# Gated cross-attention and quantised feed-forward on one core: a new order of the first two batches, of the loads and of every engine's list

## The chip, the core and the metric

The kernel runs on one core of a Trainium2 chip. The metric is the device time of one execution in microseconds. The engines of the core are PE (TensorE), DVE (VectorE), ACT (ScalarE), POOL (GpSimd) and SP (SyncE, which here only starts transfers); transfers run on 16 DMA engines.

## What is computed

Eight batches of 256 rows of 512 numbers. First attention of the normalised x on the context (16 heads of 32, causal, the context is both keys and values), then a feed-forward layer whose input and hidden values are rounded to integers row by row and whose weights are only signs with one scale:

```python
x = x + tanh(g_xattn) * mha(layernorm(x), ctx, ctx)       # 8 x 256 x 512, 16 heads, causal
x = x + tanh(g_ffn) * ffn(layernorm(x))
def bit_linear(x, w, b, dim_in):
    x_q = activation_quant(simple_rms_norm(x, dim_in))    # round(x * 127 / rowmax), clipped, / scale
    w_q = sign(w) * mean(abs(w))
    return einsum('bsd,od->bso', x_q, w_q) + b
ffn(x) = bit_linear(gelu(bit_linear(x, w1, b1, 512)), w2, b2, 2048)
```

## The kernel before, in words

The code is written engine by engine. Each engine has a list of small steps, and the order of the list is the order of the work on that engine; steps of different engines meet only in semaphores. So the order by hand in these five lists sets everything. n counts batches of attention, f batches of feed-forward, p the eight pairs of heads of a batch, g its four groups of four heads.

**Sources.** DVE takes mean and variance of x (`stats1`, L1244 to L1251), POOL the power -1/2 (`norm1` on POOL, L432), DVE the normalised xn (`norm1`, L1259). q and k are split into a high and a low half-precision part: ACT writes the high parts (`q_high` L680, `k_high` L691), DVE the low ones (`q_low` L1266, `k_low` L1310) into q_src and k_src. The scale of k comes from its largest element: `k_largest` (DVE, L1274, needs v loaded), `spread_k` (PE, L886), `k_largest_all` (DVE, L1282), `k_scales`. A fixed part of the sources is filled once by POOL: memsets and affine selects (L435 to L442), signalled by src_made.

**Transposes.** SP starts the transfers in order: `turn_qk(n, half)` (L319) transposes the sources of eight heads into q_stack and k_stack, four transposes for a half. On the same queue stand `load_x`, `load_v`, `place_b1`, `move_h` (transposes of the hidden values, L356) and `store`.

**Attention.** For every pair PE makes `scores(n, p)` (L904 to L909) in the two PSUM banks of ps_s[1]; DVE takes the row maxima (`row_max`, L1319), which frees the banks for the next pair. After eight pairs `split_max` (DVE), `turn_max` (PE, L916) and `spread_max` (DVE, L1337, L1340) put the maxima into q_stack, and PE makes the scores again, transposed and with the maximum subtracted (`shifted`, L932 and L933, in the two banks of ps_s[0]). ACT takes `exp` (L737), POOL zeroes the masked part (`mask_probs`, L533), PE multiplies with v (`times_v`, L947), ACT copies out (`keep_oT`, L746), PE turns back (`turn_back`, L961), DVE divides (`scale_att`), POOL adds the residual (`add_residual`, L544).

**Weights.** Eight pieces of 1 MB through four buffers (`load_weights`, started by ACT, L643); ACT takes signs (`sign_weights`, L651) and sums of absolute values (`sum_weights`, L658), DVE the sums of the last two pieces. PE's `sum_w2` (L1045) needs all eight signed.

**Feed-forward.** `y_stats` to `y_round` on DVE, `split_dq` and `gain_of_y` on POOL; PE `turn_dq`, `turn_y`, eight `up` steps (L1016, L1018), ACT `gelu` and `square`, DVE `largest_h` (L1409), POOL `rms_gain` and `rms_limit`, rounding by DVE (first half, L1417) and POOL (second half), transposes by SP, PE `down` (L1035), DVE `finish`.

The lists have a start (batches 0 and 1, scores of batch 2), a loop over n = 2 to 7 with f = n - 2, and an end (f = 6 and 7). What a wait looks like:

```python
if p:
    pe.wait_ge(scores_used, PAIRS * n + p)        # scores: the pair before has been read
...
dve.wait_ge(v_loaded[n % 2], 16 * (n // 2 + 1))   # k_largest
...
act.wait_ge(x_loaded[0], 16)                      # ahead of the first weights
act.wait_ge(v_loaded[0], 16)
```

## Time and profile before

| | us |
|---|---|
| median of 3 runs | 367.59 (366.02 to 367.81) |
| the profiled execution, its time | 368.0 |
| its span, first to last instruction | 366.3 |
| PE busy | 292.6 (80%) |
| DVE busy | 275.4 (75%) |
| ACT busy | 242.1 (66%) |
| POOL busy | 202.7 (55%) |
| mean granted clock of PE | 0.972 of full speed |

The page gives one execution. A busy time is the sum of an engine's instructions; an idle time in square brackets stands just ahead of an instruction and is put down to what ended it. The span is cut into forty slices on the page; each digit is a busy share in tenths. The chain of waits is followed back from the last instruction.

### The profile page before, as it was taken

The page shows a single profiled execution, that of the slowest core. Times are in us where ns is not written, and L with a number is a line of the kernel's source. Part 1 is how long each engine was busy: PE and PEld are TensorE (multiplying, and loading weights), DVE is VectorE, ACT ScalarE, POOL GpSimd, SP SyncE. Part 2 cuts the span into 40 slices and gives each one's busy share as a digit, 9 for nine tenths or more (in the row PEclk, how much of TensorE's full clock was granted, in tenths as well). Part 3 has the DMA queues.
Part 4 walks back from the last instruction along what each step waited for, and adds up shares of the span by engine and source line. Part 5 has one row for each costly group of instructions (what it writes and reads, how often), then busy time and mean ns, then how long its engine had stood idle before and what let it go on. Part 6 is the DMA issues. An engine that isn't in the chain of part 4 may idle for free.

```text
span 366.3 us, 6067 instructions
## 1 busy us (share of the span) xinstructions
PE 292.6 (80%) x1996; PEld 164.5 (45%) x1996; DVE 275.4 (75%) x518; ACT 242.1 (66%) x348; POOL 202.7 (55%) x383
## 2 busy tenths in 40 slices
PE   0005519848989799799979997999799999989996
PEld 0002216525644465356635662566256644544442
DVE  5275727897899968999899989898967695466651
ACT  1652847934978578677867785868587388757840
POOL 5430102453534567647765776468555856777680
PEclk9999999987999699999999998999899999999999
DMA  4879995099279111992199209930993041260366
GB/s 146 342 144 235 350 215 92 2 233 251 93 143 204 29 29 30 205 226 59 22 203 232 65 14 195 217 94 2 176 147 80 2 88 30 57 88 0 60 143 172
DMA packets 112622, 46.84 MB, mean 128 GB/s; under 512 B 103760, under 2 KB 103760, under 8 KB 112080
## 3 DMA queue, kind: packets, MB, share of 16 engines
q1 hardware_dynamic: 109904, 38.07, 50.8%
q10 hardware_dynamic: 2688, 8.39, 6.9%
q8 instruction: 16, 0.26, 0.3%
q14 instruction: 14, 0.11, 0.1%
HBM read 17.05 MB, written 4.19 MB: 58 GB/s over the span
## 4 chain that ended last, share of the span: by engine, by line
PE 47%; DVE 20%; DMA 10%; issue 7%; SPq 7%; POOL 5%; ACT 3%; POOLq 0%; DVEq 0%; ACTq 0%
PE ps_f L1035 9%; PE ps_q L947 9%; PE ps_f L1016 7%; DMA v_in<-in_ctx 6%; SPq L319 6%; DVE neg_max L1319 5%; PE ps_s L1035 4%; PE ps_s L932 4%; PE ps_s L909 3%; PE ps_s L906 3%; PE ps_f L961 3%; DVE k_src L1310 3%; DVE q_src L1266 3%; DMA q_stack<-q_src 2%; PE ps_s L904 2%
## 5 line engine op out<-in xcount | busy, mean ns | idle before, releaser
L533 POOL TENSOR_SCALAR_AFFINE_SELECT pT<-pT 128x256 f32<-128x256 f32 x128 | 51.0, 424 | 59.9 <-ACT pT L737 58.1
L1319 DVE TENSOR_REDUCE neg_max<-ps_s 128x6 f32<-128x768 f32 x64 | 61.0, 953 | 30.5 <-PE ps_s L909 30.1
L737 ACT ACTIVATE pT<-ps_s,exp_scale 128x768 f32<-128x768 f32 x64 | 57.6, 900 | 39.4 <-PE ps_s L933 38.4
L1016 PE MATMUL ps_f<-w_sign,yT 128*128 128x512 f16 x256 | 68.4, 391 | 2.0 <-DVE att L1351 0.9
L719 ACT ACTIVATE h<-ps_f,dq_y 128x512 f32<-128x512 f32 x64 | 43.0, 685 | 21.9 <-PE ps_f L1018 21.1
L947 PE MATMUL ps_q<-pT,v_aug 128*64 128x256 f32 (+1 forms) x512 | 55.7, 348 | 0.9 <-POOL pT L533 0.9
L904 PE MATMUL ps_s<-k_stack,q_stack 96*128 96x128 f16 x128 | 30.4, 237 | 23.2 <-DVE neg_max L1319 14.1
L1035 PE MATMUL ps_f<-w_sign,hT 128*128 128x512 f16 x192 | 45.2, 379 | 0.0
L947 PEld LDWEIGHTS ps_q<-pT,v_aug 128*64 128x64 f32 x512 | 32.6, 142 | 21.3 <-issue 9.1
L1409 DVE TENSOR_REDUCE amax_h<-h 128x1 f32<-128x1024 f32 x32 | 38.6, 1213 | 4.4 <-ACT h L719 4.2
L1016 PEld LDWEIGHTS ps_f<-w_sign,yT 128*128 128x128 f16 x256 | 23.8, 100 | 34.6 <-ACT h L719 6.8
L909 PE MATMUL ps_s<-mask,ident_b 128*128 128x256 bf16 x128 | 38.8, 303 | 0.0
L906 PE MATMUL ps_s<-k_stack,q_stack 96*128 96x256 f16 x128 | 38.5, 301 | 0.0
L544 POOL TENSOR_TENSOR x_mid<-x_in,att 128x256 f32<-128x256 f32 x32 | 26.9, 841 | 19.8 <-DVE att L1351 19.2
L746 ACT ACTIVATE oT<-ps_q 128x256 f32<-128x256 f32 x64 | 24.1, 381 | 16.2 <-PE ps_q L947 16.2
L729 ACT ACTIVATE junk<-h 128x1024 bf16<-128x1024 f32 x32 | 33.5, 1049 | 0.3
L932 PE MATMUL ps_s<-q_stack,k_stack 128*128 128x256 f16 x128 | 30.3, 290 | 3.4 <-DVE q_stack L1340 1.9
L904 PEld LDWEIGHTS ps_s<-k_stack,q_stack 96*128 96x128 f16 x128 | 13.5, 105 | 33.9 <-DVE neg_max L1319 18.2
L1035 PEld LDWEIGHTS ps_f<-w_sign,hT 128*128 128x128 f16 x192 | 18.5, 98 | 19.0
L933 PE MATMUL ps_s<-q_stack,k_stack 128*128 128x128 f16 x128 | 26.3, 229 | 0.0
L1018 PE MATMUL ps_f<-b_parts,dq_partsT 128*128 128x512 bf16 x64 | 24.8, 387 | 0.0
L886 PE MATMUL ps_s<-ident_f,k_amax 128*128 128x128 f32 x8 | 2.8, 344 | 27.0 <-DMA k_stack<-k_src 19.0
(128 smaller groups left out, 564.7 us busy)
## 6 DMA issues: line engine op xcount, KB each, us to landing
x_in<-in_x SPq DMA_DIRECT2D x8, 512.0 KB, 4.0
v_in<-in_ctx SPq DMA_DIRECT2D x8, 512.0 KB, 5.3
out_y<-y_out SPq DMA_DIRECT2D x16, 256.0 KB, 2.3
h<-in_w1T ACTq DMA_DIRECT2D x2, 1024.0 KB, 11.6
h<-in_w2T ACTq DMA_DIRECT2D x2, 1024.0 KB, 9.7
h_int<-in_w1T ACTq DMA_DIRECT2D x1, 1024.0 KB, 6.0
hT<-in_w1T ACTq DMA_DIRECT2D x1, 1024.0 KB, 8.1
h_int<-in_w2T ACTq DMA_DIRECT2D x1, 1024.0 KB, 6.8
```

What stands on the lines that cost most here:

```text
L533: last = pool.affine_select(out=diag, in_=diag, pattern=[[0, 2], [1, P]], compare_op=ALU.is_ge, fill=0.0, base=0, channel_multiplier=-1)
L719: act.activation(h[t][:, part * 512:(part + 1) * 512], ps_f[k % 2][:, :], ACT.Gelu, scale=dq_y[f % 2][:, t:t + 1]).then_inc(gelu_done, 1)
L737: act.activation(pT[p % 4][:], ps_s[0][:, :, 0:CAUSAL], ACT.Exp, scale=exp_scale[n % 2][:]).then_inc(exp_done, 1)
L904: pe.matmul(s[:, 0:P], q[:, 0:P], k[:, 0:P], start=True, stop=False, skip_group_check=True)
L906: pe.matmul(s[:, P:CAUSAL], q[:, P:S], k[:, 0:S], start=False, stop=False, skip_group_check=True)
L909: last = pe.matmul(diag, ident_b[:], mask[:, None, :].to_broadcast((P, 2, P)), start=False, stop=True, skip_group_check=True)
L932: pe.matmul(s[:, 0:S], k[:, 0:P], q[:, 0:S], start=True, stop=True)
L947: last = pe.matmul(ps_q[p % 2][2 * HD * j:2 * HD * (j + 1), 0, queries], v_aug[:, k, 2 * p + j, :], pT[p % 4][:, j, keys], start=k == 0, s ...
L1016: pe.matmul(ps_f[k % 2][:, :], yT[:, c, t, :], w1_sign[:, c, cols], start=c == 0, stop=False)
L1035: last = pe.matmul(bank, hT[t][:, i, :], w2_sign[:, i, :], start=False, stop=i == NI - 1)
L1319: dve.tensor_reduce(neg_max[:, :, 2 * p:2 * p + 2].rearrange("p s h -> p h s"), ps_s[1][:, :, 0:CAUSAL].rearrange("p h (s k) -> p h s k", ...
L1409: dve.tensor_reduce(amax_h[:, t, half:half + 1], h[t][:, cols], AX.X, ALU.max, apply_absolute_value=True).then_inc(amax_h_ready, 1)
```

## The change

Four things are done together.

1. In batch 0 the scores of even pairs go to ps_s[1] as before and those of odd pairs to ps_s[0]; a pair waits for the maximum of the pair two before it. `spread_k(1)` moves from pair 0 to pair 2.
2. SP starts the loads of x and v of batch 1 right behind those of batch 0, ahead of the four small loads. ACT's first weight piece waits for batch 1's loads, the second and third piece are started after `q_high(1)`.
3. POOL fills the sources (`make_src`) ahead of its first `norm1`; the other constants come after it, and the fills of v_aug, b1_parts and dq_partsT after `norm1(1)`.
4. The lists of all engines are in another order, in the start, in the loop and at the end.

```diff
@@ SP
             load_x(0)
             load_v(0)
+            load_x(1)
+            load_v(1)
             sp.dma_start(gates[:, 0:1], g_xattn.to_broadcast((P, 1))).then_inc(small_loaded, 16)
...
-            load_x(1)
-            load_v(1)
@@ POOL
+            make_src()
+            norm1(0)
+            make_consts()
+            norm1(1)
+            clear()
             copy_v(0)
             mask_probs(0, 0)
+            norm1(2)
...
@@ ACT
-                if piece == 2:
+                if piece == 0:
+                    act.wait_ge(x_loaded[1], 16)
+                    act.wait_ge(v_loaded[1], 16)
+                elif piece == 2:
                     act.wait_ge(k_stacked[0][1], STACKED)
...
-            act.wait_ge(x_loaded[0], 16)
-            act.wait_ge(v_loaded[0], 16)
-            load_weights(0)
-            load_weights(1)
...
+            load_weights(0)
             q_high(0)
             k_high(0)
+            tanh()
             take_weights(0)
+            q_high(1)
+            load_weights(1)
+            load_weights(2)
+            k_high(1)
             take_weights(1)
...
@@ PE
-                if p:
+                bank = ps_s[0] if n == 0 and p % 2 else ps_s[1]
+                if n == 0:
+                    if p == 0:
+                        pe.wait_ge(consts_made, 5)
+                    elif p >= 2:
+                        pe.wait_ge(scores_used, p - 1)
+                elif p:
                     pe.wait_ge(scores_used, PAIRS * n + p)
...
-                if n + 1 < B and p == (KEYS_AT if n else 0):
+                if n + 1 < B and p == KEYS_AT:
                     spread_k(n + 1)
...
                 turn_y(f, 0)
+                if f == 0:
+                    sum_w2()
                 turn_y(f, 1)
                 up(f, 0)
-                if f == 0:
-                    sum_w2()
                 up(f, 1)
-                turn_max(n)
                 up(f, 2)
                 up(f, 3)
+                turn_max(n)
@@ POOL, in the loop
+                mask_probs(n, 3)
+                rms_limit(f, 1)
                 mask_probs(n, 4)
-                split_dq(n - 1)
-                add_residual(n, 0)
-                rms_gain(f, 1)
+                add_b2(f)
                 mask_probs(n, 5)
```

The orders at three places, as the programs list them (x2 is two alike in a row).

DVE at the very start, before: from the largest element of v(0) (k_amax) to the first row maxima (neg_max).

```order
L1274 TENSOR_REDUCE k_amax<-v_in 128x1
L1259 TENSOR_SCALAR xn<-x_in,mv_q,rstd_q 128x512 x2
...
L1297 TENSOR_SCALAR k_scale<-k_pow 128x1
L1274 TENSOR_REDUCE k_amax<-v_in 128x1
L1266 TENSOR_TENSOR q_src<-xn,q_src 128x16x32 x2
L1310 SCALAR_TENSOR_TENSOR k_src<-v_in,k_scale,k_src 128x16x32 x2
L1244 BN_STATS bn_q<-x_in 128x6 x2
```

The same place now:

```order
L1299 TENSOR_REDUCE k_amax<-v_in 128x1
L1284 TENSOR_SCALAR xn<-x_in,mv_q,rstd_q 128x512 x2
...
L1322 TENSOR_SCALAR k_scale<-k_pow 128x1
L1291 TENSOR_TENSOR q_src<-xn,q_src 128x16x32 x2
L1335 SCALAR_TENSOR_TENSOR k_src<-v_in,k_scale,k_src 128x16x32 x2
L1269 BN_STATS bn_q<-x_in 128x6 x2
...
L1299 TENSOR_REDUCE k_amax<-v_in 128x1
```

The second k_amax, which reads v(1), stood ahead of the low parts of batch 0 and now stands behind them and behind the statistics of x(1).

PE in a pass of the loop (f = 1), before: the `up` steps (four products of w1, one of the bias) and turn_max (max_hl).

```order
L1016 MATMUL ps_f<-w_sign,yT 128x512 x4
L1018 MATMUL ps_f<-b_parts,dq_partsT 128x512
L1016 MATMUL ps_f<-w_sign,yT 128x512 x4
L1018 MATMUL ps_f<-b_parts,dq_partsT 128x512
L916 MATMUL ps_s<-ident_h,max_hl 32x128 x2
L1016 MATMUL ps_f<-w_sign,yT 128x512 x4
```

The same place now:

```order
L1041 MATMUL ps_f<-w_sign,yT 128x512 x4
L1043 MATMUL ps_f<-b_parts,dq_partsT 128x512
L1041 MATMUL ps_f<-w_sign,yT 128x512 x4
L1043 MATMUL ps_f<-b_parts,dq_partsT 128x512
L941 MATMUL ps_s<-ident_h,max_hl 32x128 x2
L1041 MATMUL ps_f<-w_sign,yT 128x512 x4
```

Ahead of turn_max there are now four `up` steps (the last two of them are shown) where there were two.

DVE in a pass (f = 1), before: the largest of h (amax_h), of v (k_amax), the maxima of the next batch (neg_max) and the rounding of h (h_int).

```order
L1409 TENSOR_REDUCE amax_h<-h 128x1
L1274 TENSOR_REDUCE k_amax<-v_in 128x1
L1319 TENSOR_REDUCE neg_max<-ps_s 128x2x3
L1417 TENSOR_SCALAR h_int<-h,qs_h 128x1024
L1319 TENSOR_REDUCE neg_max<-ps_s 128x2x3
```

The same place now:

```order
L1435 TENSOR_REDUCE amax_h<-h 128x1 x2
L1330 TENSOR_SCALAR exp_scale<-k_pow 128x1
L1345 TENSOR_REDUCE neg_max<-ps_s 128x2x3
L1443 TENSOR_SCALAR h_int<-h,qs_h 128x1024
L1299 TENSOR_REDUCE k_amax<-v_in 128x1
L1345 TENSOR_REDUCE neg_max<-ps_s 128x2x3
```

The largest of v, which needs a load, has moved behind the first maximum of the next batch and the rounding.

## Rows read from the trace of the kernel before

**Rows 1.** The page, 40 slices of 9.16 us: DMA engines' busy share in tenths.
```profile
DMA  4879995099279111992199209930993041260366
```

**Rows 2.** Chain of waits, whole run (start us, us, what).
```profile
4.34 12.98 DMA v_in<-in_ctx
```

**Rows 3.** Timeline of PE (start, us, line, operation, [idle before <-releaser]).
```profile
27.07 0.31 PE L904 MATMUL ps_s<-k_stack,q_stack 96*128 96x128 f16 x1
...
48.33 0.40 PE L932 MATMUL ps_s<-q_stack,k_stack 128*128 128x256 f16 x1 [0.84 <-DVE q_stack L1340]
...
54.40 0.27 PE L904 MATMUL ps_s<-k_stack,q_stack 96*128 96x128 f16 x1 [5.25 <-issue]
```

**Rows 4.** Stretches: busy of PE, PEld, DVE, ACT, POOL; clock, DMA share, GB/s.
```profile
28.66:48.33 19.67, 9.11 (x44) 4.65 (x45) 13.75 (x30) 12.23 (x10) 1.79 (x2) 1.00 1.03 275
...
54.40:104.07 49.67, 39.73 (x323) 25.23 (x323) 40.63 (x90) 35.12 (x46) 20.67 (x46) 0.93 0.58 130
...
104.07:143.56 39.49, 36.57 (x249) 21.35 (x248) 34.45 (x63) 27.94 (x42) 23.41 (x44) 0.91 0.46 89
...
143.56:180.71 37.15, 33.64 (x249) 19.66 (x248) 33.46 (x64) 27.36 (x41) 24.59 (x46) 1.00 0.63 129
...
104.07:366.30 262.23, 241.03 (x1619) 133.18 (x1618) 205.87 (x374) 179.87 (x278) 167.42 (x309) 0.97 0.52 104
```

**Rows 5.** Timeline of PE in the loop.
```profile
186.90 0.28 PE L916 MATMUL ps_s<-ident_h,max_hl 128*32 128x128 f16 x2 [2.17 <-DVE max_hl L1332]
...
188.21 1.03 PE L1016 MATMUL ps_f<-w_sign,yT 128*128 128x512 f16 x4
...
197.15 0.23 PE L904 MATMUL ps_s<-k_stack,q_stack 96*128 96x128 f16 x1 [0.56 <-DVE neg_max L1319]
...
292.76 0.28 PE L974 MATMUL ps_q<-ident_b,dq_parts 128*9 128x128 bf16 x2
```

**Rows 6.** Timeline of DVE, first 45 us.
```profile
17.35 1.22 DVE L1274 TENSOR_REDUCE k_amax<-v_in 128x1 f32<-128x1024 f32 x1 [6.89 <-DMA v_in<-in_ctx]
...
18.49 1.28 DVE L1266 TENSOR_TENSOR q_src<-xn,q_src 128x512 f16<-128x512 f32 x2
...
19.69 1.41 DVE L1310 SCALAR_TENSOR_TENSOR k_src<-v_in,k_scale,k_src 128x512 f16<-128x512 f32 x2
...
23.61 2.84 DVE L1259 TENSOR_SCALAR xn<-x_in,mv_q,rstd_q 128x512 f32<-128x512 f32 x2 [0.83 <-POOL rstd_q L432]
...
40.83 0.96 DVE L1319 TENSOR_REDUCE neg_max<-ps_s 128x6 f32<-128x768 f32 x1 [1.34 <-PE ps_s L909]
```

**Rows 7.** Timeline of SP's queue.
```profile
19.25 2.70 SPq L319 DMA_TRANSPOSE q_stack<-q_src  x2
```

**Rows 8.** Stretches at the start, columns as in rows 4.
```profile
2.00:4.00 2.00, 0.00 (x0) 0.00 (x0) 0.00 (x0) 0.00 (x0) 1.43 (x7) 1.00 0.97 311
4.00:6.00 2.00, 0.00 (x0) 0.00 (x0) 1.62 (x6) 0.00 (x0) 0.00 (x0) 1.00 0.58 213
```

**Rows 9.** Timeline of ACT and its queue, first 20 us.
```profile
5.72 2.00 ACTq L643 DMA_DIRECT2D h<-in_w1T  x2
...
7.75 1.28 ACT L671 ACT_TABLE_LOAD   x1 [7.75 <-issue]
...
11.35 1.99 ACT L680 ACTIVATE q_src<-xn 128x1024 f16<-128x1024 f32 x2
...
13.24 2.17 ACT L691 ACTIVATE k_src<-v_in,k_scale 128x1024 f16<-128x1024 f32 x2
...
17.99 1.89 ACT L658 ACTIVATE junk<-h 128x2048 bf16<-128x2048 f32 x1
```

**Rows 10.** Timeline: a fill on POOL, and norm1(2) on DVE.
```profile
23.52 1.80 POOL L445 MEMSET b_parts<- 128x2048 bf16 x1
...
57.63 1.14 DVE L1259 TENSOR_SCALAR xn<-x_in,mv_q,rstd_q 128x512 f32<-128x512 f32 x2
```

**Rows 11.** The page, DMA issues (KB each, median us to landing).
```profile
h<-in_w1T ACTq DMA_DIRECT2D x2, 1024.0 KB, 11.6
```

More of the change, by code:

```diff
@@ new lines, in make_consts @@
+            def make_consts():
+                for m in (ident_b, ident_h):
+                    order.link(pool.memset(m[:], 0.0))
+                    pool.affine_select(out=m[:], in_=m[:], pattern=[[-1, P]],
+                                       compare_op=ALU.not_equal, fill=1.0, base=0,
+                                       channel_multiplier=1).then_inc(consts_made, 1)
+                order.link(pool.memset(mask[:], 0.0))
+                pool.affine_select(out=mask[:], in_=mask[:], pattern=[[-1, P]], compare_op=ALU.is_ge,
+                                   fill=MASKED, base=0, channel_multiplier=1).then_inc(consts_made, 1)
+                order.link(pool.memset(minus_one[:], -1.0))
+                pool.memset(ones_f[:], 1.0).then_inc(consts_made, 1)
@@ L566, in _ @@
             mask_probs(1, 3)
+            gain_of_y(0)
+            norm1(3)
+            mask_probs(1, 4)
+            mask_probs(1, 5)
+            split_dq(0)
             add_residual(1, 0)
-            split_dq(0)
-            mask_probs(1, 4)
-            norm1(3)
-            mask_probs(1, 5)
             mask_probs(1, 6)
@@ L579, in _ @@
                 f = n - 2
+                gain_of_y(n - 1)
                 copy_v(n)
-                gain_of_y(n - 1)
-                add_b2(f)
+                split_dq(n - 1)
                 rms_gain(f, 0)
@@ L585, in _ @@
                 mask_probs(n, 0)
-                rms_back(f, 0)
+                round_h(f, 0)
                 mask_probs(n, 1)
@@ L1084, in _ @@
-            turn_back(0, 2)
-            scores(1, 4)
             shifted(0, 6)
-            turn_back(0, 3)
             scores(1, 5)
             times_v(0, 4)
+            turn_back(0, 2)
+            turn_back(0, 3)
             scores(1, 6)
-            times_v(0, 5)
             shifted(0, 7)
             scores(1, 7)
+            turn_back(0, 4)
+            times_v(0, 5)
             times_v(0, 6)
-            turn_back(0, 4)
+            turn_max(1)
+            times_v(0, 7)
+            shifted(1, 0)
@@ L1096, in _ @@
             turn_back(0, 5)
-            times_v(0, 7)
+            shifted(1, 1)
             turn_back(0, 6)
             turn_back(0, 7)
-            turn_max(1)
+            scores(2, 0)
+            shifted(1, 2)
             total_mag(0)
-            shifted(1, 0)
-            scores(2, 0)
-            shifted(1, 1)
+            scores(2, 1)
+            shifted(1, 3)
             times_v(1, 0)
-            shifted(1, 2)
+            shifted(1, 4)
             times_v(1, 1)
-            shifted(1, 3)
+            times_v(1, 2)
@@ L1209, in _ @@
             up(6, 6)
-            turn_dq(7)
+            turn_y(7, 0)
             up(6, 7)
@@ L1213, in _ @@
             down(5, 1, 1)
-            turn_y(7, 0)
+            turn_dq(7)
             turn_y(7, 1)
@@ L1315, in row_max @@
                 for p in pairs:
+                    bank = ps_s[0] if n == 0 and p % 2 else ps_s[1]
                     dve.wait_ge(scores_ready, PAIRS * n + p + 1)
@@ L1476, in _ @@
             k_scales(0)
-            k_largest(1)
             q_low(0)
```

367 lines of the change are left out of this document (180 added, 187 removed).

## The prediction

> **What bounds the kernel now.** I read the page first, then the chain of waits, then the timeline of each engine up to 60 us, then the busy time of the stretches between landmarks. On the page the DMA engines are at nine tenths or more in most slices from 9 to 60 us [rows 1], and the chain of waits begins with 12.98 us in one load of v [rows 2]. The landmarks are on PE: batch 0's first scores at 27.07, its first shifted pair at 48.33, batch 1's first scores at 54.40 [rows 3], the loop's first pass (turn_dq(0)) at 104.07, its second at 143.56, its last (n = 7) at 292.76 [rows 4, 5]. The run has two halves of different kind. Up to 54.40 PE waits for transposes that wait for DVE, and DVE waits for loads and for one pair of PSUM banks. From 104.07 PE is busy 241.03 of 262.23 us [rows 4]: a new order can win 21.2 us there at the very most, and a whole pass (37.15 us) holds 33.64 of PE and 33.46 of DVE, so neither engine has much to give.
>
> **The start, up to batch 0's scores.** Before, q_low(0) stands behind k_largest(1), which sits idle 6.89 us for v(1), and begins at 18.49 [rows 6]; the transposes begin at 19.25 [rows 7]. Now k_largest(1) comes after k_low(0). What sets q_low(0) next is ACT, whose first act is to wait for x(1) and v(1). The first pair of loads (1 MB) kept the DMA engines busy for about 2 x 0.97 + 2 x 0.58 = 3.1 us and was through at about 5.2 [rows 8]; the second pair, right behind it and ahead of the small loads, is through at about 8.3 (estimate). One weight issue takes 1.0 us (2.00 for two) and the table load 1.28 [rows 9]: q_high(0) starts at 8.4 + 1.0 + 1.28 = 10.7, where it was 11.35. POOL now clears the sources ahead of norm1(0), which makes xn(0) later by about half a us; that hides behind the 10.7 and costs its half us if the loads come early. q_low's first half follows the first half of q_high (1.99 for two): 10.7 + 1.0 + 0.64 = 12.4, and the first transpose goes out there instead of at 19.25. The four of a half take 1.35 us each [rows 7]; k_low ends at 12.7 + 2.17 + 0.7 = 15.6 and keeps pace. Scores begin 7.8 us behind the first issue, as before (27.07 - 19.25): at 20.2. **6.9 us gained**, bounds 4 (second pair 3 us late) and 7.5 (ACT free at once).
>
> **Batch 0's scores.** Before, a pair takes 0.96 us of DVE and 1.34 in which DVE waits for PE to refill the only pair of banks, 2.30 in all [rows 6]; from the first maximum (28.66) to the first shifted pair it is 19.67 us, 13.75 of them DVE [rows 4]. With two pairs of banks PE fills one while DVE reads the other, and DVE becomes the bound. It is free for the first maximum at 21.4: k_low ended at 21.1 and norm1(1) at 26.45 before, 5.35 us with 0.83 of wait for POOL that k_largest(1) (1.22) now covers, so 15.6 + 5.35 - 0.83 + 1.22 [rows 6]. The first maximum follows the scores by 1.6 as before, at 21.8. Then DVE's 13.75, less stats1(2) (about 1.7, which now comes after the batch), make 12.0; I add 1.0 of wait for the second half of the transposes (issued until 12.4 + 8 x 1.35 = 23.2) and 1.5 for the turn of the maxima on PE and small waits. The first shifted pair comes at 36.3 instead of 48.33: **12.0 us gained so far**.
>
> **Batch 1's transposes.** Before, PE then idles 5.25 us [rows 3] while they queue with weights and with x(2), v(2). Now two weight pieces still go out at about 25, x(2) and v(2) at 24. DMA work from 12.4 on: sixteen transposes at 1.35 = 21.6 and four portions of 1 MB at 2.5 to 3.1 = 10 to 12.4; less the last half (5.4) it ends at 38.6 to 41. I take 39.5 for scores(1, 0): **14.9 us gained**, bounds 10 (the old wait after the shifted pair, and 4 us more) and 17.
>
> **From there to the loop.** 49.67 us, with DVE at 40.63 and PE at 39.73 [rows 4]; the same work follows in another order. For a gain: DVE idles 9.0 us, of which half could go. For a loss: ACT has more weight passes left (1.89 us each for a sign or a sum [rows 9]), three of the sums now stand between exps, and turn_qk(2, 1) stands on SP behind load_x(3), which waits for all of batch 0's residuals. I take the same length and 0.4 lost: turn_dq(0) at 89.6, **14.5 us gained**; bounds 9 (three sums on the path, 5.7) and 19 (half of the 9.0).
>
> **The loop.** In a pass, turn_max(n) makes PE wait 2.17 us for split_max on DVE; it now stands two `up` steps later, each 1.03 us for its matmuls and a little for the bias [rows 5], so this wait goes unless split_max is late too. scores(n + 1, 1) waits 0.56 for a maximum that stood behind k_largest and its load; maximum and round_h now stand ahead of it, so that goes. What is late next is DVE: 33.46 us in a pass, which no order reduces, beside PE's 33.64. Two engines that feed each other so closely will still lose some 1.5 us: I take 35.1. The four passes from 143.56 to 292.76 go from 149.2 to 140.4: **8.8 us gained**; bounds 0 (the wait only changes place) and 14.6 (PE's 33.64 and no wait). The first pass, 39.49 us with PE at 36.57 and a mean granted clock of 0.91 [rows 4], part of it at 1.2 instead of 2.4 GHz, keeps its two weight sums on DVE: 37.2, **2.3 gained**, bounds 0 and 4. From 292.76 on PE hardly waits: **1.0 gained**, bounds -1 and 2. On POOL add_b2(f) now stands ahead of mask_probs(n, 5), whose product PE needs; split_dq and rms_gain left that place, so I cost it at nothing; without that cover it would be some 1.8 us a pass by POOL's nearest long row [rows 10].
>
> **Sum.** 14.5 + 2.3 + 8.8 + 1.0 = 26.6; the span of 366.3 becomes 339.7; with the 1.7 us between that span and its run's 368.0, 341.4. The median of the runs is 367.59, 0.4 below that run: **341 us**.
>
> **Where a rule speaks against the change.** norm1(1) on DVE took 2.84 us [rows 6] beside POOL's fill of b1_parts (1.80), and the same step took 1.14 with POOL idle [rows 10]. Now the fill of v_aug, equally long, follows norm1(1)'s power on POOL as well. I take 2.84; if each of its two halves stands behind a fill, it is 1.14 + 2 x 1.80 = 4.7, and the sum 343.3. The Trainium skill, page "SBUF — State Buffer", section "Who interferes with whom", says that GpSimd and a VectorE instruction in a two-port mode take a shared port pair by turns, each for its whole instruction. By that rule it is the 4.7; the trace agrees in kind (2.84 beside a fill, 1.14 without), not in size.
>
> **Rivals.**
> (A) The forecast: 341, its own range 334 to 349.
> (B) The loop keeps its period: with DVE at 33.46 of 37.15, a wait removed on PE comes back at the next maximum. For it: DVE seldom waits there now; against it: PE's two waits have one place each. Only the 14.5 stays: 353.5.
> (C) Two pairs of banks don't do what they say: the second half of the transposes, or PE, spaces the pairs as before, and the stretch keeps its 19.67 less 1.7 = 18.0, 3.5 more than my 14.5: 345. Against it: the 1.34 of wait follows every maximum.
> (D) Nobody waits after 89.6: 14.5 + 21.2 = 35.7 gained, 332.
> (E) The fills hold norm1(1), as worked out above: 343.
> (F) Slower: sum_w2 now stands ahead of up(0, 0) on PE and needs all eight weight pieces signed, while only one piece is loaded before batch 0's transposes. If the six pieces from the third on go strictly one after the other, each 11.6 us to land [rows 11] and 1.89 each for sign and sum, the last sign ends at 26 + 6 x 15.4 = 118 instead of 89.6, and the run takes 370. It decides only if sign_weights(7) ends later than about 116. Against it: the second and third piece go out together, before either is worked on.
>
> **How the numbers follow.** A 0.52, B 0.18, C 0.10, D 0.10, E 0.05, F 0.05. About 0.5% (1.8 us) is what a measurement of this kernel can tell from no change. All but F are faster by far more; 0.03 goes to the ground between B and F. A's 334 to 349 holds C and E too; for 8 in 10 it must reach towards B and D and take in the bounds of the start: 328 to 356.
>
> **What would show it.** Right: q_src's first subtraction at about 12 us, batch 0's maxima without 1.34 of wait before each, scores(1, 0) near 39.5, turn_dq(0) near 90, no wait before turn_max, passes of about 35 us. Wrong: passes of 37 with a new wait for a maximum or a mask (B); pairs still 2.3 apart (C); PE waiting ahead of the sum of w2 (F); over 5 us of wait for batch 1's transposes, which would put turn_dq(0) near 95.

## The result and the profile after

The kernel takes 357.49 us (median of 4 runs, 355.81 to 357.90); the kernel before, run beside it, 366.99. The ratio is 0.9733, with a 95% interval of 0.9691 to 0.9776: about 9.5 us faster. The forecast was 341, in a range of 328 to 356. The profiled execution took 357.42 us with a span of 355.7. Executions of one kernel differ by some us; a median is over all of them, a ratio leaves out those that are more than 1.5% above the kernel's fastest, and where a profiled execution lies far from its kernel's median its time is given.

Against the profiled run of before (368.0) 10.6 us were gained: 6.4 up to the loop, 0.6 in its first pass, 5.2 in the next four, and 1.6 were lost after that. The landmarks on PE, from its timeline (start, us, line, operation, idle before and its releaser), which answer to [rows 3]:

```profile
21.30 0.27 PE L929 MATMUL ps_s<-k_stack,q_stack 96*128 96x128 f16 x1 [13.34 <-DMA k_stack<-k_src]
...
25.60 0.47 PE L905 MATMUL ps_s<-ident_f,k_amax 128*128 128x128 f32 x1 [2.01 <-DVE neg_max L1345]
...
38.04 0.40 PE L957 MATMUL ps_s<-q_stack,k_stack 128*128 128x256 f16 x1 [0.84 <-DVE q_stack L1366]
49.85 0.27 PE L929 MATMUL ps_s<-k_stack,q_stack 96*128 96x128 f16 x1 [10.99 <-issue]
```

Batch 0's scores start at 21.30 (before 27.07), its first shifted pair at 38.04 (48.33): 10.3 us ahead. Then PE stands idle for 10.99 us, and batch 1's scores come at 49.85, only 4.6 us ahead of 54.40. What it waits for stands in SP's queue, the transposes (answering to [rows 7]), and beside it in ACT's queue, the weight loads (start, us from the first issue to the last one's end):

```profile
19.28 2.70 SPq L319 DMA_TRANSPOSE q_stack<-q_src  x2
22.02 2.72 SPq L319 DMA_TRANSPOSE k_stack<-k_src  x2
...
32.54 2.83 SPq L319 DMA_TRANSPOSE q_stack<-q_src  x2
35.53 11.33 SPq L319 DMA_TRANSPOSE k_stack<-k_src  x2
```
```profile
24.73 0.39 ACTq L661 DMA_DIRECT2D h<-in_w1T  x1
26.64 0.33 ACTq L661 DMA_DIRECT2D h_int<-in_w1T  x1
34.80 0.34 ACTq L661 DMA_DIRECT2D hT<-in_w1T  x1
```

Two transposes take 2.7 us, but the two that start at 35.53 take 11.33: weight piece 3, 1 MB, was issued at 34.80 (into hT, which serves as its buffer). In stretches of 2 us (busy of PE, PEld, DVE, ACT, POOL; clock, DMA engines' busy share, GB/s):

```profile
34.00:36.00 2.00, 0.00 (x0) 0.00 (x0) 2.00 (x3) 2.00 (x4) 0.00 (x0) 1.00 1.21 259
36.00:38.00 2.00, 0.39 (x2) 0.13 (x2) 1.41 (x8) 1.69 (x1) 0.00 (x0) 1.00 1.55 109
38.00:40.00 2.00, 0.82 (x4) 0.39 (x4) 1.97 (x4) 1.10 (x2) 0.12 (x1) 1.00 1.74 65
40.00:42.00 2.00, 0.00 (x0) 0.00 (x0) 0.99 (x4) 1.69 (x2) 1.33 (x3) 1.00 1.18 78
42.00:44.00 2.00, 0.00 (x0) 0.00 (x0) 0.00 (x0) 0.00 (x0) 0.00 (x0) 1.00 0.30 42
```

From 36 to 42 us the engines count as busy and move 65 to 109 GB/s; a busy DMA share alone would have looked like full use. From 42 to 44 us they are mostly idle (a share of 0.30), though neither the load nor the transposes are through.

On DVE and POOL, up to the first maximum (answering to [rows 6, 10]):

```profile
19.50 5.18 DVE L1284 TENSOR_SCALAR xn<-x_in,mv_q,rstd_q 128x512 f32<-128x512 f32 x2
24.61 1.80 DVE L1345 TENSOR_REDUCE neg_max<-ps_s 128x6 f32<-128x768 f32 x2
```
```profile
19.20 1.80 POOL L454 MEMSET v_aug<- 128x2048 f32 x1
20.95 1.80 POOL L455 MEMSET b_parts<- 128x2048 bf16 x1
22.69 0.31 POOL L456 MEMSET dq_partsT<- 128x256 bf16 x1
22.95 0.20 POOL L457 MEMSET offset<- 128x128 f16 x1
23.25 1.16 POOL L467 TENSOR_SCALAR v_aug<-v_in,tanhs 128x1024 f32<-128x1024 f32 x1
```

norm1(1) took 5.18 us, from 19.50 to 24.68, beside the two fills and the three short steps that POOL takes right behind them (until 24.41): rival E, and more than its 4.7. Behind it the maxima come two in 1.80 us, without the wait of 1.34: the two pairs of banks do what they were to do.

The loop (stretches, columns as above; before in [rows 4]; the first is the first pass, then three of the four passes):

```profile
97.69:136.62 38.93, 35.24 (x249) 20.27 (x248) 34.86 (x65) 29.43 (x45) 23.28 (x45) 0.96 0.55 104
136.62:172.76 36.14, 34.48 (x248) 19.39 (x248) 33.60 (x64) 26.90 (x41) 25.47 (x46) 1.00 0.64 132
172.76:208.96 36.20, 34.47 (x249) 19.37 (x248) 33.66 (x64) 26.90 (x41) 25.55 (x46) 1.00 0.63 131
208.96:245.16 36.20, 34.49 (x249) 19.34 (x248) 33.58 (x64) 26.91 (x41) 25.53 (x46) 1.00 0.69 131
```

A pass is 36.2 us, not 35.1. The wait of 2.17 before turn_max is gone; PE waits 1.63 us in all between 172.76 and 208.96, but its busy time has risen from 33.64 to 34.47. DVE's largest wait in a pass is one on POOL:

```profile
188.33 0.75 DVE L1443 TENSOR_SCALAR h_int<-h,qs_h 128x1024 f16<-128x1024 f32 x1 [1.28 <-POOLq L490]
```

### The profile page after: what moved, and what is told of

Same layout as the page of the kernel before. It is cut to its first block, busy times and chain, and to the rows that moved or that the text cites. A ratio compares the mean times of both kernels' runs of the same rounds, so it can differ in the third digit from the quotient of the medians.

```text
span 355.7 us, 6069 instructions
## 1 busy us (share of the span) xinstructions
PE 290.1 (82%) x1996; PEld 162.3 (46%) x1996; DVE 276.3 (78%) x518; ACT 239.8 (67%) x348; POOL 207.5 (58%) x383
## 4 chain that ended last, share of the span: by engine, by line
DVE 37%; PE 31%; POOL 10%; issue 10%; DMA 6%; ACT 4%; SPq 1%; ACTq 0%; POOLq 0%; DVEq 0%
DVE neg_max L1345 8%; PE ps_q L972 6%; PE ps_f L1060 5%; PE ps_s L1060 4%; DMA q_stack<-q_src 4%; PE ps_f L1041 3%; DVE k_src L1335 3%; DVE q_src L1291 2%; DVE bn_y L1386 2%; PE ps_s L957 2%; POOL pT L543 2%; DMA v_in<-in_ctx 2%; DVE amax_y L1402 2%; PE ps_s L934 2%; PE ps_s L931 2%
## 5 line engine op out<-in xcount | busy, mean ns | idle before, releaser
L543 POOL TENSOR_SCALAR_AFFINE_SELECT pT<-pT 128x256 f32<-128x256 f32 x128 | 54.6, 451 | 53.5 <-ACT pT L753 50.1
L1345 DVE TENSOR_REDUCE neg_max<-ps_s 128x6 f32<-128x768 f32 x64 | 60.6, 950 | 20.6 <-PE ps_s L934 20.2
L1041 PE MATMUL ps_f<-w_sign,yT 128*128 128x512 f16 x256 | 65.9, 380 | 3.0 <-ACT h L735 1.9
L972 PE MATMUL ps_q<-pT,v_aug 128*64 128x256 f32 (+1 forms) x512 | 57.0, 347 | 1.9 <-POOL pT L543 1.7
L735 ACT ACTIVATE h<-ps_f,dq_y 128x512 f32<-128x512 f32 x64 | 42.5, 683 | 11.2 <-PE ps_f L1043 10.2
L554 POOL TENSOR_TENSOR x_mid<-x_in,att 128x256 f32<-128x256 f32 x32 | 28.3, 902 | 7.5 <-DVE att L1377 7.1
L958 PE MATMUL ps_s<-q_stack,k_stack 128*128 128x128 f16 x128 | 25.8, 227 | 0.0
L1443 DVE TENSOR_SCALAR h_int<-h,qs_h 128x1024 f16<-128x1024 f32 x16 | 12.4, 773 | 16.1 <-POOLq L490 16.1
## 6 DMA issues: line engine op xcount, KB each, us to landing
hT<-in_w1T ACTq DMA_DIRECT2D x1, 1024.0 KB, 13.5
```

What stands on the lines that cost most here:

```text
L543: last = pool.affine_select(out=diag, in_=diag, pattern=[[0, 2], [1, P]], compare_op=ALU.is_ge, fill=0.0, base=0, channel_multiplier=-1)
L735: act.activation(h[t][:, part * 512:(part + 1) * 512], ps_f[k % 2][:, :], ACT.Gelu, scale=dq_y[f % 2][:, t:t + 1]).then_inc(gelu_done, 1)
L972: last = pe.matmul(ps_q[p % 2][2 * HD * j:2 * HD * (j + 1), 0, queries], v_aug[:, k, 2 * p + j, :], pT[p % 4][:, j, keys], start=k == 0, s ...
L1041: pe.matmul(ps_f[k % 2][:, :], yT[:, c, t, :], w1_sign[:, c, cols], start=c == 0, stop=False)
L1345: dve.tensor_reduce(neg_max[:, :, 2 * p:2 * p + 2].rearrange("p s h -> p h s"), bank[:, :, 0:CAUSAL].rearrange("p h (s k) -> p h s k", k=P ...
```

## The experiments

The landmarks of the profiled executions, and the times. The kernel before was run anew beside each group of kernels (e1 to e4, e5 to e8, e9 to e12, e13c to e15, e16 and e17), with medians of 366.6 to 368.8, so kernels of different groups are compared by the ratio.

| kernel | median, us | ratio to before, 95% | first shifted pair | scores(1,0) | turn_dq(0) |
|---|---|---|---|---|---|
| before | 366.99 | | 48.33 | 54.40 | 104.07 |
| the change | 357.49 | 0.9733 (0.9691 to 0.9776) | 38.04 | 49.85 | 97.69 |
| e1_w3_early | 350.71 | 0.9544 (0.9500 to 0.9587) | 38.08 | 42.28 | 90.10 |
| e2_w3_late (profiled: 356.11) | 353.14 | 0.9584 (0.9512 to 0.9657) | 41.92 | 44.94 | 97.20 |
| e3_fills_first | 353.30 | 0.9620 (0.9581 to 0.9660) | 38.31 | 44.63 | 93.25 |
| e4_old_loop (profiled: 357.43) | 359.48 | 0.9792 (0.9732 to 0.9851) | 38.28 | 43.80 | 92.67 |
| e5_one_bank | 355.59 | 0.9699 (0.9646 to 0.9753) | 44.56 | 47.54 | 95.39 |
| e6_w0_late (profiled: 356.59) | 351.33 | 0.9559 (0.9492 to 0.9626) | 45.00 | 48.23 | 96.99 |
| e7_f32_joined | 350.91 | 0.9582 (0.9522 to 0.9643) | 39.76 | 43.45 | 90.87 |
| e8_old_tail | 349.37 | 0.9527 (0.9477 to 0.9577) | 38.60 | 43.29 | 91.05 |
| e9_fill_wait | 349.09 | 0.9465 (0.9413 to 0.9518) | 37.76 | 42.77 | 90.31 |
| e10_fill_joined | 346.00 | 0.9421 (0.9377 to 0.9466) | 37.72 | 42.46 | 89.88 |
| e11_w0_early (profiled: 347.05) | 349.99 | 0.9526 (0.9490 to 0.9561) | 38.50 | 42.10 | 89.99 |
| e12_start | 352.99 | 0.9594 (0.9538 to 0.9650) | 39.17 | 42.35 | 96.48 |
| e13c_fills | 347.60 | 0.9451 (0.9383 to 0.9519) | 38.80 | 42.29 | 90.64 |
| e13_w1_wait | 346.37 | 0.9416 (0.9344 to 0.9489) | 35.30 | 42.30 | 89.53 |
| e14_loads_apart | 351.43 | 0.9548 (0.9478 to 0.9619) | 36.50 | 39.92 | 97.34 |
| e15_apart_early | 349.62 | 0.9423 (0.9317 to 0.9529) | 35.38 | 38.56 | 96.28 |
| e16_second_half | 348.46 | 0.9422 (0.9355 to 0.9490) | 35.27 | 38.72 | 94.63 |
| e17_second_early (profiled: 347.33) | 345.04 | 0.9321 (0.9243 to 0.9399) | 34.49 | 37.90 | 91.64 |

### Is it the load of piece 3 beside the transposes?

e1 issues weight piece 3 right behind piece 2, e2 twelve us later, behind exp(0, 1). The edit of e1:

```diff
             load_weights(2)
+            load_weights(3)
             k_high(1)
             take_weights(1)
             sign_weights(2)
-            load_weights(3)
             exp(0, 0)
```

> The changed kernel with one step moved on ACT: the load of weight piece 3 is started right behind that of piece 2 (at about 27 us) instead of at 34.80, 0.7 us ahead of batch 1's k transposes. Theory 1 (that load and the transposes, started together, slow each other): the k transposes' issue falls from 11.33 us to some 3, scores(1, 0) comes at 40 to 42 instead of 49.85, and the run gains 4 to 9 us: 349 to 353. Theory 2 (the sum of the work that is queued by then, four portions and sixteen transposes, is what makes them wait, whichever comes first): scores(1, 0) stays within 2 us of 49.85 and the time within 2 us of 357.5.

> The changed kernel with the load of weight piece 3 behind exp(0, 1) on ACT, which runs only after batch 1's first scores, and its sign behind exp(0, 5). Theory 1: as with the early load, scores(1, 0) at 40 to 42, since nothing collides; some of it may be lost again in the second half of the transposes, which then meets the load: 350 to 355. Theory 2: one portion less ahead of the transposes is worth 2.5 to 3 us, scores(1, 0) at about 47, time 354 to 356. Theory 3 (the transposes are slow by themselves there, from source or target): scores(1, 0) stays at 49.85.

In e1 piece 3 goes out at 28.96; batch 1's first four transposes take 4.86 and 2.63 us, scores(1,0) come at 42.28 instead of 49.85, and the run is 6.8 us shorter (ratio 0.9544 against 0.9733, intervals apart). In e2, whose nearest load went out 4 us ahead of them, the four take 2.61 and 2.60. So it is the load beside them that makes the transposes long. How long varies: in e3 and e4 below, which have piece 3 in the place that it has in the change (issued at 35.48 and 34.00), the two k transposes took 5.73 and 5.59 us, not 11.33, and the load landed after 6.3 and 6.2 us, not 13.5. About 5.5 us can be the two transposes and the load in turn (2.7 and 2.5 to 3.1); what doubles it in the change's execution no run shows. e1's run is 2.6 us shorter than that of e3, run beside it (the intervals just overlap). Both e1 and e2 leave scores(1,0) behind the 39.5 of the prediction: in e1 the transposes begin only at 32.58, when DVE has made their source; in e2 (44.94) the second half of batch 0's transposes was late, piece 2, which waits for them, going out at 32.44.

### The fills

e3 has POOL clear v_aug and the others ahead of its step of norm1(1), so that they don't fall beside DVE's:

```diff
             make_consts()
-            norm1(1)
             clear()
+            norm1(1)
             copy_v(0)
```

> The changed kernel with POOL's fills of v_aug and b1_parts ahead of its norm1(1), where POOL stands idle from 9.8 to 18.5 us, so that none runs beside norm1(1) on DVE. If the fills hold DVE (5.18 us for two halves now), norm1(1) falls to about 1.0 and batch 0's first maximum comes at about 22.4 instead of 24.61; the first shifted pair at about 35 to 36 instead of 38.04. If batch 1's transposes then still collide with the load of piece 3, the time gains 0 to 3 us only (354 to 358); if the start is a plain chain, 4 us (353.5). If DVE is held by something else, norm1(1) stays above 4 us.

norm1(1) on DVE fell from 5.18 to 1.67 us. The first shifted pair did not move (38.31): PE now waited 3.38 us ahead of scores(0, 4) for the second half of batch 0's transposes. They had been in time only because norm1(1) was slow; why, the last group of experiments shows. The run is still shorter than the change's (ratio 0.9620 against 0.9733, intervals apart): scores(1,0) came at 44.63, with 5.73 us for the two k transposes, as said above.

### The two pairs of banks

e5 has e1's lists and batch 0's scores in one pair of banks again:

```diff
-                bank = ps_s[0] if n == 0 and p % 2 else ps_s[1]
+                bank = ps_s[1]
...
-                    elif p >= 2:
-                        pe.wait_ge(scores_used, p - 1)
+                    else:
+                        pe.wait_ge(scores_used, p)
```

> The lists of e1_w3_early (350.7 us; first maximum 23.8, first shifted pair 38.1, batch 1's first scores 42.3, turn_dq(0) 90.0), but batch 0's scores go back to one pair of banks. Theory 1 (the two bank pairs are what took the wait off each maximum): the 1.34 us of DVE's wait returns behind each of the seven later maxima wherever no other DVE work fills it, some 3.7 us in all, so the first shifted pair comes at about 41.8, batch 1's transposes begin about 2.6 us later, turn_dq(0) lies 2.6 to 3.7 us later and the run takes about 354. Theory 2 (the transposes of batch 1 set the end of the start anyway): the first shifted pair is as late, but turn_dq(0) moves by less than 1 us and the run takes 351.

The first shifted pair came at 44.56, 6.5 us later than in e1 (expected 3.7); turn_dq(0) 5.3 later, the run 4.9 longer. PE's waits for each maximum came back, as in

```profile
34.51 0.29 PE L929 MATMUL ps_s<-k_stack,q_stack 96*128 96x128 f16 x1 [1.05 <-DVE neg_max L1345]
36.81 0.29 PE L929 MATMUL ps_s<-k_stack,q_stack 96*128 96x128 f16 x1 [1.05 <-DVE neg_max L1345]
39.11 0.29 PE L929 MATMUL ps_s<-k_stack,q_stack 96*128 96x128 f16 x1 [1.05 <-DVE neg_max L1345]
```

one pair in 2.30 us, just as before. The banks were worth what the prediction took them for, and more.

### The loop and the end

e4 has the start of the change with the loop and the end of the kernel before; e8 has e1's lists with only what follows the loop from the kernel before.

> The changed kernel's start with the loop and the end of the kernel before, on all engines. If the gain of the change is 6.4 us of the start, 5.8 us of the loop and -1.6 us of the end, as the two traces read, this loses 4.2 us: 361 to 362.5, with the waits of 2.17 us before turn_max back. If the loop's gain is only the start's gain passed on differently, it stays at 357 to 358.5.

> The lists of e1_w3_early, but what follows the loop (the last two feed-forwards) goes by the lists of the kernel before on every engine. Theory 1 (the new lists behind the loop lose the time): from turn_dq(6) on the run takes 42.1 us, as in the kernel before, instead of 43.1, and the run takes 349.6. Theory 2 (the loss lies in the loop's last pass or follows from it): it stays at 43.1 or gets longer, and the run takes 350.7 or more.

e4: passes of 37.70 to 37.88 us, 151.3 for four, 73.6 from there on, run 359.48. The change's four passes are 7.3 us shorter than that (5.2 shorter than before's) and its end is 1.5 longer. But all four of e4's passes went at a granted clock of 0.95, the change's at 1.00. At 1.00 the first two of the four took 37.15 and 36.87 us before and take 36.14 and 36.20 now, so at the same clock the order gives 0.7 to 1.0 us a pass; whether the order also brings the clock, the runs don't show. The median, 359.48, lies below the 361 to 362.5 that were expected for this sum, and its interval overlaps with the change's, since e4's start, by the same lists as the change's, was 5 us shorter in its trace (turn_dq(0) at 92.67): scores(1,0) came at 43.80. e8: 42.29 us from turn_dq(6) on instead of 43.14 in e1: the end's new lists lose 0.85 of the 1.6, and 0.5 is lost in the loop's last pass (31.95 us, before 31.48).

Why is a pass 36.2 and not 35.1? e7 joins PE's fp32 steps, as before; e9 exchanges two neighbours on DVE, so that k_largest (1.21 us) fills the wait of 1.28 for POOL (on top of e8); e10 does both.

```diff
-                round_h(f, 0)
                 if n + 2 < B:
                     k_largest(n + 2)
+                round_h(f, 0)
```

> The lists of e1_w3_early, but in the loop PE's list puts the fp32 steps (times_v and turn_back) next to each other as the kernel before had them: 6 separate groups of fp32 matmuls in a pass instead of 11; turn_max keeps its new place, and no work changes. Theory 1 (PE became busier in the new order, 34.47 us in a pass instead of 33.62, because each change between fp32 and 16-bit work costs some 0.17 us): PE's busy time falls back to about 33.6, the passes take 35.3 to 35.5 instead of 36.2, and the run takes about 346. Theory 2 (the pass is set by DVE's chain, 33.6 us with its waits): PE's busy time falls but waits take its place, passes stay at 36.2 and the run at 350.7, or a wait for masks or maxima makes them longer.

> The lists of e8_old_tail (349.4 us; passes of 36.2 us with DVE busy 33.6), with two neighbours on DVE exchanged in the loop: k_largest(n + 2), 1.21 us, now ahead of round_h(f, 0), which waits 1.28 us for POOL's rms_limit. Theory 1 (DVE's chain sets the pass, and that wait is its last large one): the wait shrinks to about 0.1, the four passes that have a k_largest (f = 0 to 3) become 1.0 to 1.2 us shorter, 35.0 instead of 36.2, and the run takes about 345. Theory 2 (PE sets the pass, 34.4 us of work and 1.7 of waits that do not come from there): the passes stay within 0.4 us of 36.2 and the run at 349.

> As e9_fill_wait, and PE's fp32 steps joined as in e7_f32_joined. Theory 1 (once DVE's wait is gone, PE's 34.4 us come next, and the 0.5 us that the joining takes off them count): passes of 34.5, the run 2 us below e9_fill_wait. Theory 2 (the joined order makes PE wait for maxima and for h, 0.9 and 0.3 us, which stays): passes as in e9_fill_wait or up to 0.5 us longer.

e7: PE's busy time fell from 34.5 to 33.9 a pass, and the passes were 35.80, 36.21, 36.56 and 34.90: 0.5 us won over the four, with PE now waiting 0.91 for a maximum. Two times_v that stand together are one row of 16 matmuls in 1.52 us, where one alone is 0.87, so 0.22 is saved for each pair joined. e9, the same stretches of its passes:

```profile
129.94:165.22 35.28, 34.10 (x248) 19.42 (x247) 33.34 (x64) 26.91 (x41) 25.38 (x46) 1.00 0.69 135
165.22:200.51 35.29, 34.11 (x249) 19.45 (x248) 33.36 (x64) 26.91 (x41) 25.41 (x46) 1.00 0.65 135
200.51:236.92 36.41, 34.27 (x249) 19.37 (x248) 32.94 (x64) 26.91 (x41) 25.39 (x46) 1.00 0.70 131
```

Two passes lose 0.9 us each; in the third a transfer of h is 0.95 late on PE instead. So in two passes DVE's wait for POOL was 0.9 us of their length, not the 1.0 to 1.2 expected. That DVE alone sets a pass is not shown: PE is busy 34.10 of 35.28 us here, DVE 33.34. In the medians e9 (349.09) can't be told from e8 (349.37), nor e10 (346.00) surely from e9; e10's passes are 35.17, 34.97, 35.92 and 34.77.

### Sources of batch 0 earlier

q_high(0) begins at 11.91, 0.6 us past the old 11.35, since ACT first waits for x(1) and v(1). e6 takes that wait behind q_high(0) and k_high(0) (on e1); e11 lets piece 0 wait for x(0) and v(0) only (on e9); e12 adds the fills of e3 and a later x(2), v(2).

```diff
                 if piece == 0:
-                    act.wait_ge(x_loaded[1], 16)
-                    act.wait_ge(v_loaded[1], 16)
+                    act.wait_ge(x_loaded[0], 16)
+                    act.wait_ge(v_loaded[0], 16)
```

> The lists of e1_w3_early, but ACT issues the load of weight piece 0, with its wait for x(1) and v(1), only behind q_high(0) and k_high(0). Theory 1 (that wait is what sets batch 0's sources): q_high(0) begins at about 8.4 instead of 11.1, the first transpose at about 10.3 instead of 13.0, batch 0's scores at about 17.8 instead of 20.5, and turn_dq(0) and the end come about 2.5 us earlier: 348. Theory 2 (DVE's norm1(1), beside the fills, or batch 0's second half of transposes sets the pace behind it): the scores begin earlier, but the first shifted pair stays within 1 us of 38.1 and the run at 350.5.

> As e9_fill_wait, but ACT's load of weight piece 0 waits for x(0) and v(0) only, as the kernel before had it, and so goes out at about 5.7 beside x(1) and v(1) instead of at 9.4 to 10.2. Theory 1 (ACT's wait sets batch 0's sources, and a weight load slows the transposes only while both are under way): q_high(0) begins at 8.3 instead of 11 to 12, the first two transposes go out at about 10.1 and take under 4 us, not the 7.11 of e6_w0_late where the load went out at 9.98; batch 0's scores come at 18 to 19 instead of 20.5 to 22, and the run takes 2 us less than e9_fill_wait. Theory 2 (the 4 MB and the transposes take their time in whatever order): the first transposes crawl (6 us or more), scores come at 21 or later, and the run is as e9_fill_wait.

> As e11_w0_early, with POOL's fills behind... ahead of norm1(1) (as in e3_fills_first), and x(2), v(2) on SP behind the first half of batch 1's transposes. Theory 1 (norm1(1)'s 5.2 us beside the fills hold the first maximum, and 1 MB of loads less beside batch 0's second half lets that half land in time): norm1(1) takes under 2 us, maxima begin at 20 to 21, scores(0,4) no longer waits for transposes by over 1 us, the first shifted pair comes at 33 to 34.5 instead of 38, and the run takes 3 us less than e11_w0_early. Theory 2 (transposes hold the pace): the first shifted pair within 1.5 us of e11_w0_early's, or later through the later x(2) and v(2), and no gain.

The sources did come early: q_high(0) at 8.24, 8.20, 8.27, the first transposes at 10.1 in all three. But the first two took 7.11, 5.04 and 6.21 us instead of 2.7, beside the load of piece 0 (issued at 9.98, 5.57 and 5.85), so that scores(0,0) came at 21.98, 20.02 and 21.14 (20.91 in e1, 21.17 in e9). None of the three made the run shorter. From scores(1,0) to turn_dq(0) e12 took 54.1 us and e11 47.9; the later x(2), v(2) are the likely reason (3.63 us of it PE waits ahead of scores(1,4), whose transposes went out right behind them), but were not tried alone. e15 and e17 below have e11's edit on other lists, with scores(0,0) 1.6 and 0.8 us earlier than in e14 and e16; their medians are 1.8 and 3.4 us lower, with intervals that overlap.

### What makes the second half of batch 0's transposes late

Up to here, in the kernels with piece 1 issued 0.35 to 0.64 us ahead of the end of the last transposes' issue, piece 2, which waits for their landing, went out 4.3 to 5.7 us behind that end (seven of them; 7.5 and 10.1 in e2 and e6, profiled at 356.11 and 356.59); in the four where piece 1 went out together with that end (the change, e8, e9, e10) 1.9 to 2.3 us behind it. e13 tests it against e13c, both on e10 with e3's fills; e14 to e17 keep the later loads away too.

```diff
-                elif piece == 2:
+                elif piece in (1, 2):
                     act.wait_ge(k_stacked[0][1], STACKED)
```

> As e10_fill_joined (346.0 us; batch 0's last two transposes issued until 24.4, weight piece 1 at 24.4, scores(0,4) waiting 0.4 us for a maximum, first shifted pair 37.7, turn_dq(0) 89.9), with POOL's fills behind norm1(1)'s power instead of beside DVE's norm1(1), as in e3_fills_first. Theory 1 (a weight load that is issued before the last transposes of batch 0 makes their landing late): norm1(1) falls from 5.2 to 1.7 us, so q_high(1) and with it weight piece 1 go out before 24.0, ahead of the end of the last transposes' issue; these land 4 to 10 us behind it instead of 2, scores(0,4) waits 2 us or more for them, and the first shifted pair stays at 37 to 39. Theory 2 (how late they land has to do with something else): they land within 2.5 us of their issue, and the first shifted pair comes at 34.5.

> As e13c_fills, and weight piece 1 waits on ACT for batch 0's last transposes to land, as piece 2 does. Theory 1: the last transposes land within 2.5 us of the end of their issue (24.4), at about 26.5, scores(0,4) waits less than 1 us for them, and the first shifted pair comes at 34 to 35; batch 1's first transposes then go out at about 29, beside three weight pieces and x(2), v(2), and crawl (5 us or more for two), so that batch 1's scores gain 1 to 2 us at most: 344 to 346. Theory 2: the last transposes land as late as in e13c_fills and the first shifted pair doesn't move.

ACT's queue and the transposes of SP's around it in e13c, then in e13:

```profile
23.86 0.35 ACTq L661 DMA_DIRECT2D h<-in_w1T  x1
29.32 0.33 ACTq L661 DMA_DIRECT2D h_int<-in_w1T  x1
...
21.61 2.72 SPq L319 DMA_TRANSPOSE k_stack<-k_src  x2
```
```profile
25.79 0.35 ACTq L661 DMA_DIRECT2D h<-in_w1T  x1
26.17 0.44 ACTq L661 DMA_DIRECT2D h_int<-in_w1T  x1
26.64 0.45 ACTq L661 DMA_DIRECT2D hT<-in_w1T  x1
...
21.24 2.72 SPq L319 DMA_TRANSPOSE k_stack<-k_src  x2
29.80 7.00 SPq L319 DMA_TRANSPOSE q_stack<-q_src  x2
```

The issue of the last transposes ended at 24.33 and 23.96. With piece 1 half a us ahead of that they landed at about 29.3; with piece 1 held back, at about 25.8. The first shifted pair came at 35.30 instead of 38.80, earlier than the 36.3 of the prediction. And the gain ended at the next place: batch 1's first two transposes went out at 29.80 beside three weight pieces and x(2), v(2) and took 7.00 us; scores(1,0) stayed at 42.30, and the medians (346.37 and 347.60) can't be told apart. Here the engines moved 356 to 411 GB/s meanwhile (28 to 36 us), little below the 430 that loads move alone (the change, 30 to 32 us): the transposes were held up by loads at nearly their full rate, unlike in the change from 36 us on.

> As e13_w1_wait, with the loads of pieces 2 and 3 moved on ACT behind exp(0,1) and behind the first half of batch 1's transposes, and the signs and sums of pieces 2 to 4 later by one or two exps. Theory 1 (transposes crawl beside loads, and that is what holds batch 1's scores): batch 1's first four transposes go out from about 29 on and take about 2.7 us for two, batch 1's scores come at 37 to 38.5 instead of 42.5, turn_dq(0) at 86 and the run at 342 to 343. Theory 2 (the later weights then hold the loop's first pass or the exps between): batch 1's scores come earlier, but turn_dq(0) or turn_dq(1) doesn't, and the run stays at 345 or more.

> As e14_loads_apart, and weight piece 0 waits for x(0) and v(0) only, as in e11_w0_early: batch 0's first transposes go out at 10.1, beside that load and x(1), v(1), and take 5 to 6 us instead of 2.7. Theory 1 (what the earlier sources win the transposes lose beside the loads): batch 0's scores come 0 to 1 us earlier than in e14_loads_apart and the run is 0 to 1 us shorter. Theory 2 (all of the 3.3 us comes through): the first shifted pair and the run are 2.5 to 3.3 us earlier.

> As e14_loads_apart (351.4 us; scores(1,0) at 39.9, scores(1,4) held 6.65 us until 57.4, turn_dq(0) at 97.3), with the loads of pieces 2, 3 and 4 behind exp(0,3) and behind the second half of batch 1's transposes instead of the first. Theory 1 (that 6.65 us of wait is the same crawl again, of the second half beside three loads, and with it gone the earlier scores pay): the wait ahead of scores(1,4) falls below 1 us, scores(1,0) stays near 39.9, turn_dq(0) comes at 86 to 88 and the run at 341 to 343. Theory 2 (the weights, later by some 4 us more, are what the first pass or the stretch before it waits for): the wait goes, but turn_dq(0) or turn_dq(1) stays as late as in e13_w1_wait (89.5 and 129.4) or later, and the run at 346 or more.

> As e16_second_half, and weight piece 0 waits for x(0) and v(0) only, as in e15_apart_early (scores(0,0) at 20.6 against 22.2). Theory 1: scores(1,0) near 38.6, turn_dq(0) about 1 us earlier than in e16_second_half, 340 to 342. Theory 2 (as above): 346 or more.

With pieces 2 and 3 behind batch 1's first half (e14), its scores came at 39.92, then PE waited at scores(1,4), for the second half beside the loads of 41.83 to 43.37:

```profile
57.43 0.27 PE L931 MATMUL ps_s<-k_stack,q_stack 96*128 96x128 f16 x1 [6.65 <-issue]
```

With the loads behind the second half as well (e16) that wait is gone, and one of 6.88 us stands at 72.06, ahead of scores(2,0), whose transposes have the next load (63.42) beside them; e17 has 4.13 there. So the long transposes moved on with the loads: turn_dq(0) came at 97.34, 94.63 and 91.64 in e14, e16 and e17, no earlier than in e13 (89.53). Of the 10.2 us that e14 and the 8.7 that e16 need more than e13 from scores(1,0) to there, 6.65 and 6.88 are that one wait; what the later signs and sums on ACT cost beside it was not tried alone. e14 and e16 came out by their Theory 2; e15 and e17 (345.04, where 340 to 342 or 346 were expected) lie between their two. e17 has the lowest median of all kernels here, 345.04 us, ratio 0.9321 (0.9243 to 0.9399); its interval overlaps with those of e10 and e13, and all three are faster than the change and than the kernel before.

## Why the prediction was wrong

The direction was right, the size too large by 16 us, 8.1 of them in the start.

- **Batch 0's scores**, predicted at 20.2, came at 21.30. The second pair of loads was through at about 10.2, not 8.3; a weight issue of 0.39 us instead of 1.0 gave some of that back. The 5.8 us gained lie within the bounds of 4 and 7.5.
- **Batch 0's maxima.** 36.3 was predicted for the first shifted pair, 38.04 came. The mechanism (two pairs of banks, DVE the bound) was right, e5 shows it. The first maximum came at 24.61, not 21.8: norm1(1) began some 0.9 us late, with all that stands ahead of it, and took 5.18 us where 2.84 were taken. From there it was 13.4 us, 1.1 less than the 14.5 of the sum. That was rival E, and its price was too low by half a us: it counted two fills and left out the three short steps behind them. Before, too, norm1(1) stood beside a row of POOL's steps, three fills that end at 25.71, and its first half ended at 26.00. The 1.14 of [rows 10] was not taken with POOL idle, as the prediction reads it: POOL's masks ran there from 57.27 to 58.03. The Trainium skill, page "SBUF — State Buffer", section "Who interferes with whom", has it so: a VectorE instruction in a two-port mode and one of GpSimd take a shared port pair one at a time, each for its whole length. The traces agree: 5.18 beside POOL's five steps (5.2 from 19.20 to 24.41), 1.67 in e3 beside the last of them alone, 0.53 for a half with POOL idle (e3). Yet e3 gained nothing in the first shifted pair, since the slow norm1(1) had also kept piece 1 away from the transposes.
- **Batch 1's transposes: the step that failed.** 39.5 was predicted for scores(1, 0), at worst 44.4 (10 us gained); it was 49.85. The sum added the transposes at 1.35 us each to the loads at 2.5 to 3.1 us for 1 MB, as if they only took turns at a fixed rate, and named no load beside batch 1's transposes. Piece 3 fell on them: two transposes took 11.33 us instead of 2.7, and the load 13.5 to land. With that load elsewhere (e1, e2) the first four took 5.2 to 7.5 us in all; in the other experiments two transposes of the first two batches took up to 7.1 beside a load. Only 1.7 of the 10.35 us were lost ahead of this, at the first shifted pair. With the load in its place e3 and e4 show 5.73 and 5.59, about what turns would give, and scores(1,0) at 44.63 and 43.80, so how much of the 11.33 belongs to this order stays open. The row was there: before, the wait of 5.25 [rows 3] was put down to a queue, while two k transposes of batch 1 took 7.19 us there, beside a weight piece issued at 44.45. "Over 5 us of wait for batch 1's transposes, which would put turn_dq(0) near 95" was named as the sign of being wrong; it was 10.99 and 97.69. The two lines of before, from the queues of ACT and SP:

```profile
44.45 0.38 ACTq L643 DMA_DIRECT2D h<-in_w2T  x1
45.12 7.19 SPq L319 DMA_TRANSPOSE k_stack<-k_src  x2
```

- **From there to the loop** 47.84 us were needed, where 50.1 were taken. It was not what was lost at the transposes that was caught up here: e1, without that loss, needed 47.82.
- **The first pass** gained 0.6, predicted 2.3. It went at a mean granted clock of 0.96 here and took 38.93; at 0.91, as before [rows 4], it took 39.67 to 39.80 with the same loop (e1, e3, e5). At 1.00 it took 37.70 in e2 with the new lists and 38.10 in e4 with the old ones. So the order won 0.4 us in it at the most, and the rest went with the clock.
- **The four passes** gained 5.2, predicted 8.8. The wait before turn_max went, as predicted, and did not come back. The term was mis-sized in two ways that the runs show: PE's own busy time rose by 0.85 us (fp32 steps that stood in pairs now stand alone; joining them gave 0.5 back), and DVE, the engine next in line, had 1.28 us of wait for POOL in a pass (e9: two passes of 35.3 without it). And part of the 5.2 may not be the order's: two of the four passes before were at a clock of 0.95 with PE busy 35 us, all four now at 1.00. What sets that the runs don't show; e4 with the old lists had 0.95 again.
- **The end** lost 1.6, predicted a gain of 1.0: the new lists of the end cost 0.85 (e8), and the last pass 0.5; some 0.2 is left unexplained.

Rivals B, C, D and F did not happen: passes became shorter, the maxima had no wait of 1.34 behind them, PE still waits 1.63 us in a pass, and the sum of w2 began on PE at 98.13 without a wait.

What stays open is the mechanism in the DMA engines. The Trainium skill, page "DMA: Bandwidth & Descriptors", section "Queues, rings and completion order", says that each engine takes turns between queues a packet at a time. By that rule a transpose that is under way with a load would end later, as in e13, where the engines kept 356 to 411 GB/s. The 65 to 109 GB/s of the change from 36 to 42 us, below the rate of either alone, and the idle engines behind them do not follow from turns, and no run here shows their cause.

## What to carry to other kernels

Don't cost transposes and plain loads of different queues as a sum of their times alone: find the places in the traces where both are under way, and let their durations set the bounds (here up to 11.3 us for what takes 2.7 alone). A load that was issued half a us before the last transposes' issue ended made them land some 3 us later (e13c against e13), and a one-line wait avoids that; but look for the next transposes on which the held-back loads will fall, or the wait only moves. Before counting on a wait that goes, look for the next engine's own slack: here DVE's wait on POOL was 0.9 us of two passes, and PE's busy time was not a constant under a new order.
